# Moving the second modulation and the shift products of W1 into the first steps of a fused transformer block

## Chip, cores and metric

One core of one Trainium2 chip. The metric is the device time of one execution in microseconds, lower is better. Engines are called as in the profile: PE (TensorE matmul), PEld (its weight loads), DVE (VectorE), ACT (ScalarE), POOL (GpSimd), SP (the engine that issues the DMAs here). A name such as L1203 is line 1203 of the kernel before.

## What is computed

A transformer block with adaptive modulation on 32 sequences of 128 tokens and 144 features, 16 heads of 9 features, all in float32:

```
mod = silu(c) @ Wa + ba                       # 32 x 864
sh1, sc1, g1, sh2, sc2, g2 = split(mod, 6)    # 32 x 144 each, one row a sequence
x = x + g1 * attn(ln(x) * (1 + sc1) + sh1)    # causal, 16 heads, projections Wq Wk Wv Wp
x = x + g2 * mlp(ln(x) * (1 + sc2) + sh2)     # 144 -> 576 -> 144, silu, W1 b1 W2 b2
```

Layer normalisation has no weights of its own; its mean and variance go over the 144 features.

## The kernel before

**Stages.** The prologue loads everything, computes the first modulation (sh1, sc1), and brings the first sequences to the point where their scores can be formed. Then come 36 steps of the attention, one sequence a step, as a software pipeline: in step b the PE works on the scores of sequence b, the scores by key of b-1 and b-2, the products with the values of b-2, the output projection of b-3, and the query, key and value projection of b+2. After the last step 16 pairs of sequences go through the MLP. The functions `sequences(eng, step)` unroll the first eight steps, loop over the middle and unroll the last twelve; each engine has its own `step(i, u, behind, more)`, in which `behind` is the number of steps already done, up to 4, so that `behind == 0` marks step 0 alone. The order of the calls within `step` is the order of that engine's work; engines only meet in semaphores (`wait_ge`, `then_inc`).

**What a step does.** PE: `mask_scores` (L1145) writes the mask into two banks, `scores_by_query` (L1157) adds the scores, `maxima` on DVE (L860) takes the row maxima, `maxima_parts` on POOL splits them, `transpose_m` on PE (L1170) turns them, `evacuate_mT` on ACT (L630) copies them out and `place_maxima` on SP (L288) sends them into the operand `qkT`. Then `scores_by_key` (L1184) forms scores less maxima, `exponentials` on ACT (L639) writes P, POOL clears the upper triangle, `weigh` on PE (L1203) multiplies by the values. `front_x` (L1106, L1107) turns the normalised input of b+3, `scale_y` on ACT (L589, L590) and on DVE (L830, L832) applies the modulation, `front_qkv` (L1123 to L1129) projects, `evacuate_high` on ACT (L613) and `residuals` on DVE (L846, L850) split q and k into bfloat16 parts, `split` on POOL finishes the stack, and `turn` on SP (L298) starts the DMA transpose whose result is `qkT`.

**The shift terms.** The shift row of a modulation enters through the weights: the PE multiplies the shift by the weight matrix (`times_weights`, L1102 and L1103), and DVE places the 32 result rows, split in a high and a low part, in spare rows of `wqkv_rest` (prologue) or `w1_rest` (`place_shift2`, L960 and L962). For W1 it takes two products of 288 columns (`shift_weights(0)` and `(1)`), both into bank 2, so the second waits for `place_shift2(0)`. Before the change they stand in steps 0 and 1.

**The second modulation** (sh2, sc2) and the gates (g1, g2) stand at the end of the PE's prologue, in `gate_modulation` (L1088, L1089) and `second_modulation` (L1067 to L1079): 12 products, partly with the condition as the stationary operand and 144 columns of Wa moving, partly the other way round. ACT copies the results out ahead of its step 0 (L673, `evacuate_shift`, `evacuate_scale`).

**Statistics of the input.** DVE takes `bn_stats` (L769) of the sequences in four groups (0 to 1, 2 to 7, 8 to 15, 16 to 31), then `variance` (L782 to L792), ACT the square root (`deviation`, L564), DVE `inverse_deviation` (L801 to L815). Group 3 and the variance of groups 2 and 3 stand at the end of DVE's prologue, ahead of the first maxima; the inverse stands at the end of DVE's step 0. The square root in ACT's step 0 is the last one; behind it ACT loads the table of the exponential (L709).

**Unread products.** `keep_busy(10)` (L1050) issues ten products of the identity with itself into bank 4, which nothing reads, while the PE waits for the second sequence's `scale_y`.

Of the kernel before, what the change touches and what calls it, by code (L numbers as in the profile page):

```python
# [15 lines left out]
NB, T, D = 32, 128, 144  # L16
# [48 lines left out]
def build(nc, x, cond, Wq, Wk, Wv, Wp, bp, W1, b1, W2, b2, Wa, ba, out):  # L65
    gates_dram = nc.dram_tensor("gates", [NB, 2 * D], F32, kind="Internal").ap()
    ctx = ExitStack()
    with ctx:
# [30 lines left out]
        def flat(ap):  # L99
# [25 lines left out]
        wat_a = [sb(f"wat_a{n}", [128, TAIL]) for n in range(2)]  # L125
        wat_b = [sb(f"wat_b{n}", [KB + 1, TAIL]) for n in range(2)]
# [60 lines left out]
            "mod_mm shift2_mm mod2_mm gates_mm scale_ev0 scale_ev1 shift_ev0 shift_ev1 gates_ev shift_mm0 shift_mm1 shift_high shift_placed0 shift_placed1 "  # L187
# [41 lines left out]
        def _(sp):  # L229
# [77 lines left out]
            def step(i, u, behind, more):  # L307
# [42 lines left out]
        def _(pool):  # L350
# [37 lines left out]
            def tail_columns(n):  # L388

                tail = slice((3 * n + 1) * D + KA, (3 * n + 2) * D)  # L390
                g.tensor_copy(wat_a[n][:, :].rearrange("p (r c) -> p r c", c=KB),
                              wa_a[:, tail].unsqueeze(1).to_broadcast([KA, 4, KB]))
                g.tensor_copy(wat_b[n][:, :].rearrange("p (r c) -> p r c", c=KB),
# [3 lines left out]
            tail_columns(0)  # L397
# [26 lines left out]
            pool.wait_ge(s["wa2_in"], 48)  # L424
            tail_columns(1)

# [123 lines left out]
        def _(act):  # L550
# [122 lines left out]
            a.copy(gates[:, :, :], bank[B_TOK][0:NB, 0:2 * D].rearrange("p (n d) -> p n d", n=2)).then_inc(s["gates_ev"], 1)  # L673
            act.wait_ge(s["mod2_mm"], 1)
            evacuate_shift(1, bank[B_MOD2])
            evacuate_scale(1, bank[B_MOD2], 256)

            def step(i, u, behind, more):
# [20 lines left out]
                if has(-1, behind, more):  # L699
# [50 lines left out]
        def _(dve):  # L750
# [14 lines left out]
            def first_statistics(n, lo, hi):  # L765

                dve.wait_ge(s[f"x_in{n}"], 16)
# [156 lines left out]
            normalize(2, 0, "t_ready", "xT_done")  # L924
            normalize(3, 1, "t_ready", "xT_done")
# [115 lines left out]
        def _(pe):  # L1041
# [31 lines left out]
            def scale_by_column(dst, at, first, n, name):  # L1073

                mmul(dst[:, at:at + NB], wa_a[:, first:first + KA], condT[:, 0, :], start=True, stop=False)
                mmul(dst[:, at:at + NB], wa_b[:, first:first + KA], condT[0:KB + 1, 1, :], start=False, stop=True)
# [310 lines left out]
```

## Time and profile before

| | us |
|---|---|
| median of 3 runs | 302.76 |
| lowest and highest of them | 302.4, 305.22 |
| the profiled execution | 303.17 |
| its span, first to last instruction | 301.2 |
| around the span | 1.97 |

The time of a run is the device time; the span is what the trace covers, and all starts below count from its first instruction. In a timeline row the first number is the start, the second the length from the start of the first to the end of the last of the merged instructions, the rest engine, line, operation, output and inputs, shapes and count. In the chain of waits each row is a piece of the chain, with its start and length.

### The profile page before, as it was taken

The page shows a single profiled execution, that of the slowest core. Times are in us where ns is not written, and L with a number is a line of the kernel's source. Part 1 is how long each engine was busy: PE and PEld are TensorE (multiplying, and loading weights), DVE is VectorE, ACT ScalarE, POOL GpSimd, SP SyncE. Part 2 cuts the span into 40 slices and gives each one's busy share as a digit, 9 for nine tenths or more (in the row PEclk, how much of TensorE's full clock was granted, in tenths as well). Part 3 has the DMA queues.
Part 4 walks back from the last instruction along what each step waited for, and adds up shares of the span by engine and source line. Part 5 has one row for each costly group of instructions (what it writes and reads, how often), then busy time and mean ns, then how long its engine had stood idle before and what let it go on. Part 6 is the DMA issues. An engine that isn't in the chain of part 4 may idle for free.

```text
span 301.2 us, 11839 instructions
## 1 busy us (share of the span) xinstructions
PE 280.5 (93%) x3584; PEld 226.3 (75%) x3584; DVE 218.9 (73%) x632; ACT 226.4 (75%) x612; POOL 198.0 (66%) x492
## 2 busy tenths in 40 slices
PE   5898989999998999999999997887899999999995
PEld 3455557777776777777777775665799999999995
DVE  7789678898987988989888897985385535445340
ACT  5253578999998999999999996756857667575753
POOL 7434188999998999999999898876634232323221
PEclk9996599999999999999999999999999999999999
DMA  3995348758759456475665674731113223231322
GB/s 81 275 213 111 71 82 93 138 98 124 120 101 143 86 108 129 91 137 102 113 123 96 133 104 87 102 73 15 32 41 68 52 53 65 43 74 39 76 42 59
DMA packets 88243, 28.56 MB, mean 95 GB/s; under 512 B 70048, under 2 KB 87891, under 8 KB 88212
## 3 DMA queue, kind: packets, MB, share of 16 engines
q1 hardware_dynamic: 88212, 28.17, 50.6%
q8 instruction: 16, 0.26, 0.4%
q14 instruction: 15, 0.12, 0.1%
HBM read 8.73 MB, written 2.40 MB: 37 GB/s over the span
## 4 chain that ended last, share of the span: by engine, by line
PE 58%; DVE 12%; issue 9%; POOL 9%; ACT 6%; DMA 3%; POOLq 1%; SPq 1%; ACTq 1%; DVEq 0%
PE bank L1347 13%; PE bank L1203 6%; PE bank L1330 3%; PE bank L1332 3%; PE bank L1333 3%; PE bank L1331 3%; PE bank L1145 3%; PE bank L1184 3%; ACT stack L613 3%; PE bank L1228 3%; POOL P L449 3%; DVE mx L860 2%; DMA qkT<-stack 2%; ACT P L639 2%; PE bank L1157 2%
## 5 line engine op out<-in xcount | busy, mean ns | idle before, releaser
L860 DVE TENSOR_REDUCE mx<-bank 128x4 f32<-128x512 f32 x128 | 82.1, 683 | 9.5 <-PE bank L1157 9.5
L639 ACT ACTIVATE P<-bank 128x512 f32<-128x512 f32 x128 | 72.6, 593 | 11.0 <-PE bank L1184 10.9
L449 POOL TENSOR_SCALAR_AFFINE_SELECT P<-P 128x512 f32<-128x512 f32 x128 | 78.6, 637 | 3.0 <-ACT P L639 2.9
L733 ACT ACTIVATE hT<-bank,b1c 128x256 f32<-128x256 f32 (+1 forms) x80 | 36.3, 474 | 27.5 <-PE bank L1333 27.5
L1347 PE MATMUL bank<-w,hT 128*128 128x144 f32 (+1 forms) x320 | 41.9, 286 | 0.0
L613 ACT CAST stack<-bank 128x432 bf16<-128x432 f32 x64 | 30.6, 532 | 14.9 <-PE bank L1129 14.1
L1347 PEld LDWEIGHTS bank<-w,hT 128*128 128x128 f32 (+1 forms) x320 | 40.2, 190 | 0.0
L412 POOL COPY tn<-tn 128x32 f32<-128x32 f32 x64 | 13.7, 214 | 35.8 <-DVE tn L821 33.0
L1203 PE MATMUL bank<-P,vx 128*20 128x128 f32 (+1 forms) x1024 | 34.3, 274 | 1.3 <-issue 0.3
L529 POOL TENSOR_TENSOR xr<-xr,gated 128x144 f32 (+1 forms) x32 | 15.7, 497 | 26.6 <-DVE gated L1015 26.0
L1203 PEld LDWEIGHTS bank<-P,vx 128*20 128x20 f32 (+1 forms) x1024 | 25.4, 95 | 7.7 <-issue 3.0
L821 DVE TENSOR_SCALAR tn<-xr,rstd,nmr 128x144 f32 (+1 forms) x36 | 11.4, 351 | 26.8 <-PE bank L1107 26.7
L590 ACT ACTIVATE zrest<-bank,chosen,scaleT 128x128 fp32r<-128x128 f32 x64 | 29.2, 456 | 0.0
L1145 PE MATMUL bank<-ident,mask 64*128 64x256 bf16 x256 | 27.2, 279 | 1.2 <-DVE mx L860 1.2
L830 DVE SCALAR_TENSOR_TENSOR zl<-bank,scaleT,zh 128x128 fp32r<-128x128 f32 x64 | 22.0, 343 | 8.0 <-ACT zrest L590 7.7
L1184 PE MATMUL bank<-qkT 56*128 56x128 bf16 (+1 forms) x512 | 25.6, 219 | 1.6 <-DMA qkT<-mT 0.8
L1157 PE MATMUL bank<-qkT 56*128 56x128 bf16 (+1 forms) x512 | 26.7, 220 | 0.3 <-DMA qkT<-stack 0.3
L440 POOL TENSOR_TENSOR stack<-resid,stack 128x288 bf16<-128x288 f32 x32 | 23.4, 730 | 2.7
L1330 PE MATMUL bank<-zh,w_hi 128*128 128x256 f32 x80 | 24.0, 300 | 0.0
L589 ACT ACTIVATE zh<-bank,scaleT 128x128 fp32r<-128x128 f32 x64 | 23.4, 366 | 0.7 <-PE bank L1107 0.7
L1184 PEld LDWEIGHTS bank<-qkT 56*128 56x128 bf16 (+1 forms) x512 | 16.1, 94 | 10.3 <-issue 7.1
L460 POOL CAST mm<-mx 128x8 bf16<-128x8 f32 x64 | 12.7, 199 | 15.2 <-DVE mx L860 14.5
(160 smaller groups left out, 700.1 us busy)
## 6 DMA issues: line engine op xcount, KB each, us to landing
bcg<-gates SPq DMA_DIRECT2D x64, 72.0 KB, 2.9
out<-xr SPq DMA_DIRECT2D x15, 144.0 KB, 2.7
xr<-in_x SPq DMA_DIRECT2D x1, 1152.0 KB, 7.1
qkT<-mT SPq DMA_DIRECT2D x64, 4.0 KB
xr<-in_x SPq DMA_DIRECT2D x1, 576.0 KB, 4.9
w<-in_L_cond_W SPq DMA_DIRECT2D x2, 288.0 KB
qkT<-stack SPq DMA_TRANSPOSE x32, 4.3
xr<-in_x SPq DMA_DIRECT2D x1, 432.0 KB, 3.6
```

The costliest lines, as they stand in the source:

```text
L449: g.affine_select(out=part, in_=part, compare_op=ALU.is_ge, fill=0.0, base=0, pattern=[[0, HH // 2], [1, 128]], channel_multiplier=-1).the ...
L590: a.activation(zrest[p][:, cols], src[:, 128:256], ACT.Identity, bias=chosen[:, one], scale=scaleT[n][:, 1, one]).then_inc(s[ready], 1)
L613: last = a.copy(high_slots(p, w), src.unsqueeze(2).to_broadcast([128, H, 3, HD]))
L639: a.activation(P[p][h][:, n * HH // 2:(n + 1) * HH // 2, :], bank[ST_BANK[n]][:, :].rearrange("p (h t) -> p h t", t=128), ACT.Exp, scale=S ...
L733: a.activation(hT[q][0:n, c, :], bank[h_bank(j)[c]][0:n, 0:256], ACT.Silu, bias=b1c[0:n, c:c + 1]).then_inc(s["silu_done"], 1)
L860: v.tensor_reduce(mx[:, h, n * HH // 2:(n + 1) * HH // 2], bank[k][:, :].rearrange("p (h t) -> p h t", t=128), AX.X, ALU.max)\
L1145: mmul(bank[k][:, :].rearrange("p (h t) -> p h t", t=128)[:, :, 64 * half:64 * half + 64], mask[rows, half, :], ident2[rows, :].unsqueeze( ...
L1157: last = mmul(bank[k][:, c * 128:(c + 1) * 128], operand(u, 0, head), operand(u, 1, head), start=False, stop=True, skip_group_check=True)
L1184: last = mmul(bank[ST_BANK[n]][:, c * 128:(c + 1) * 128], operand(u, 1, head), operand(u, 0, head), start=True, stop=True)
L1203: last = mmul(bank[B_CTX][32 * c:32 * c + rows, h * 128:(h + 1) * 128], vx[u][:, head, 0:rows], P[p][h][:, n * HH // 2 + c, :], start=(e = ...
L1330: mmul(dst, w1_hi[:, f], zh[q][:, :], start=True, stop=False)
L1347: last = mmul(bank[5 + t][:, 0:D], hT[q][0:n, c, t * 128:(t + 1) * 128], w2[0:n, c, :], start=(c == 0), stop=(c == FC - 1))
```

## The change

DVE, ACT, PE, POOL and SP all change, in the prologue and in steps 0 to 3 alone. The last two arguments of `scale_by_column` and the buffers `wat_a`, `wat_b` lose their second copy; `mod2` is a new buffer of 32 rows.

```diff
@@ SP, step
+                if has(0, behind, more):
+                    place_maxima(i, u, 0)
                 if behind == 0:
                     sp.wait_ge(s["gates_ev"], 1)
                     sp.dma_start(gates_dram.rearrange("b (n d) -> b n d", n=2), gates[:, :, :])...
-                if has(0, behind, more):
-                    place_maxima(i, u, 0)
@@ POOL, prologue
-            pool.wait_ge(s["wa2_in"], 48)
-            tail_columns(1)
@@ ACT, prologue
             deviation(2, GROUPS[1], GROUPS[2])
+            act.wait_ge(s["norm_ready"], 4)
+            normalize1(0, 2)
             evacuate_high(0, 1)
             scale_y(0, 2)
-            act.wait_ge(s["gates_mm"], 1)
-            a.copy(gates[:, :, :], ...)
-            act.wait_ge(s["mod2_mm"], 1)
-            evacuate_shift(1, bank[B_MOD2])
-            evacuate_scale(1, bank[B_MOD2], 256)
+            normalize1(0, 3)
+            def later_modulation():
+                act.wait_ge(s["gates_mm"], 1)
+                a.copy(gates[:, :, :], ...).then_inc(s["gates_ev"], 1)
+                act.wait_ge(s["mod2_mm"], 1)
+                src = bank[B_MOD2][0:NB, :]
+                a.copy(mod2[:, 0:D + KA], src[:, 0:D + KA])
+                a.copy(mod2[:, D + KA:D + KA + TAIL]..., src[:, D + KA:2 * D]...).then_inc(s["mod2_ev"], 1)
+            def modulation_by_column():
+                act.wait_ge(s["mod2_T"], 1)
+                part = [bank[B_MOD2][:, 2 * D + k * NB:2 * D + (k + 1) * NB] for k in range(4)]
+                for c, k in ((0, KA), (1, KB)):
+                    last = a.copy(shiftT[1][0:k, c, :]..., part[c][0:k, :]...)
+                last.then_inc(s["shift_ev1"], 1)
+                a.add(scaleT[1][:, 0, :], part[2], 1.0)
+                a.add(scaleT[1][0:TAIL, 1, :], part[3][0:TAIL, :], 1.0).then_inc(s["scale_ev1"], 1)
@@ ACT, step
                     evacuate_mT(*later(i, u, -1), 1)
+                if behind == 1:
+                    modulation_by_column()
                 if has(2, behind, more):
                     evacuate_high(*later(i, u, 2))
...
-                if has(-1, behind, more):
+                if has(-1, behind, more) and behind > 1:
                     exponentials(*later(i, u, -1), 0, 0)
...
                     scale_y(*later(i, u, 3))
+                if behind == 1:
+                    deviation(3, GROUPS[2], NB)
+                    a.activation(table[:, :], cond_silu[:, D:D + 1], ACT.Exp)
+                    exponentials(*later(i, u, -1), 0, 0)
                 if has(-1, behind, more):
                     exponentials(*later(i, u, -1), 0, 1)
                 if behind == 0:
-                    deviation(3, GROUPS[2], NB)
-                    a.activation(table[:, :], cond_silu[:, D:D + 1], ACT.Exp)
+                    later_modulation()
+                if behind == 3:
+                    act.wait_ge(s["norm_ready"], 6)
@@ DVE, prologue
-            normalize(2, 0, "t_ready", "xT_done")
-            normalize(3, 1, "t_ready", "xT_done")
             first_statistics(2, GROUPS[2], GROUPS[3])
             residuals(0, 1)
             scale_y(0, 2)
-            first_statistics(3, GROUPS[3], NB)
-            dve.wait_ge(s["stats"], 4)
-            variance(st1, GROUPS[2], NB)
+            first_statistics(3, GROUPS[3], GROUPS[3] + 5)
@@ DVE, step
-                if has(2, behind, more) and behind > 0:
+                if has(2, behind, more) and behind > 1:
                     scale_y(*later(i, u, 2))
+                if behind == 3:
+                    place_shift2(1)
...
                     maxima(i, u, 0)
+                if behind == 0:
+                    first_statistics(3, GROUPS[3] + 5, GROUPS[3] + 8)
+                if behind == 1:
+                    dve.wait_ge(s["stats"], 6)
+                    variance(st1, GROUPS[2], NB)
...
                 if behind == 0:
+                    scale_y(*later(i, u, 3))
+                    first_statistics(3, GROUPS[3] + 8, NB)
+                if behind == 2:
                     inverse_deviation(3, GROUPS[2], NB, 0)
                     place_shift2(0)
-                if behind == 1:
-                    place_shift2(1)
-                if behind == 2:
+                if behind == 3:
                     w1_low_tail()
@@ PE, prologue
-            def gate_modulation():
-            def second_modulation():
...
+            def later_modulation():
+                pe.wait_ge(s["wa2_in"], 48)
+                for k, first, step, name in ((B_TOK, 2 * D, 3 * D, "gates_mm"), (B_MOD2, 3 * D, D, "mod2_mm")):
+                    dst = bank[k][0:NB, 0:2 * D].rearrange("p (n d) -> p n d", n=2)
+                    cols = [[step, 2], [1, D]]
+                    mmul(dst, condT[:, 0, :], view(wa_a, first, cols), start=True, stop=False)
+                    mmul(dst, condT[0:KB + 1, 1, :], view(wa_b, first, cols, KB + 1), start=False, stop=True)\
+                        .then_inc(s[name], 1)
+            def modulation_by_column():
+                pe.wait_ge(s["mod2_ev"], 1)
+                at = 0
+                for k, n in enumerate((KA, KB, KA, TAIL)):
+                    last = tr(bank[B_MOD2][0:n, 2 * D + k * NB:2 * D + (k + 1) * NB], mod2[:, at:at + n], ...)
+                    at += n
+                last.then_inc(s["mod2_T"], 1)
...
             front_x(0, 1)
-            keep_busy(10)
+            keep_busy(5)
             front_qkv(0, 1)
             front_x(0, 2)
-            gate_modulation()
-            second_modulation()
+            keep_busy(8)
             pe.wait_ge(s["vconsts"], 2)
             pe.wait_ge(s["mask_ready"], 1)
-            pe.wait_ge(s["wp_in"], 48)
@@ PE, step
                     scores_by_query(i, u, 0)
+                if behind == 1:
+                    modulation_by_column()
...
                     front_x(*later(i, u, 3))
-                if behind in (0, 1):
-                    shift_weights(behind)
+                if behind == 0:
+                    later_modulation()
+                if behind in (1, 2):
+                    shift_weights(behind - 1)
...
+                if behind == 3:
+                    pe.wait_ge(s["wp_in"], 48)
                 if has(-3, behind, more):
                     project(*later(i, u, -3))
```

## Rows read from the trace of the kernel before

**Rows 1.** Page, part 1: busy time, share of span, instructions.
```profile
PE 280.5 (93%) x3584; PEld 226.3 (75%) x3584; DVE 218.9 (73%) x632; ACT 226.4 (75%) x612; POOL 198.0 (66%) x492
```

**Rows 2.** Windows: length, busy PE, PEld, DVE, ACT, POOL (count); clock, DMA, GB/s.
```profile
23.00:24.00 1.00, 1.00 (x8) 0.71 (x6) 1.00 (x6) 0.00 (x0) 1.00 (x3) 1.00 0.79 179
...
25.00:26.00 1.00, 0.66 (x2) 0.66 (x3) 0.96 (x6) 0.20 (x2) 0.00 (x0) 0.68 1.13 215
...
39.00:40.00 1.00, 1.00 (x17) 0.59 (x18) 0.41 (x1) 0.35 (x2) 1.00 (x1) 1.00 0.02 3
```

**Rows 3.** Chain of waits in order of time: start, length, what.
```profile
22.51 3.37 DVE st L769 x16
...
32.26 0.47 DVE w_rest L960
...
43.38 0.10 DVE resid L846
...
44.21 1.20 DVE mx L860 x2
...
46.87 0.46 PE bank L1123
...
47.72 0.20 PE bank L1129
...
49.54 1.07 PE bank L1203 x32
...
51.30 0.32 PE bank L1145 x4
...
56.53 0.32 PE bank L1145 x4
```

**Rows 4.** Timeline of PE, end of the prologue and start of step 0.
```profile
15.57 3.79 PE L1050 MATMUL bank<-identb 128*128 128x512 bf16 x10
...
20.30 0.43 PE L1088 MATMUL bank<-wa_a,condT 128*32 128x144 f32 x2
...
24.35 0.39 PE L1145 MATMUL bank<-ident,mask 64*128 64x256 bf16 x4
```

**Rows 5.** SP: first DMA transpose, timeline row, and its time to landing.
```profile
18.41 2.93 SPq L298 DMA_TRANSPOSE qkT<-stack  x1
...
DMA to landing us min/median/max: 5.7/5.7/5.7
```

**Rows 6.** Timeline of PE: shift products of step 0, starts of steps 2, 3.
```profile
29.70 1.17 PE L1102 MATMUL bank<-w,shiftT 128*128 128x288 f32 x2
...
30.80 1.32 PE L1103 MATMUL bank<-w_tail,shiftT 16*128 16x288 f32 x2
...
39.49 0.39 PE L1145 MATMUL bank<-ident,mask 64*128 64x256 bf16 x4
...
44.86 0.28 PE L1145 MATMUL bank<-ident,mask 64*128 64x256 bf16 x1
```

**Rows 7.** Timeline of ACT: square root, table; copies of the modulation; step 1.
```profile
24.45 0.27 ACT L568 COPY shiftT<-bank 128x128 f32<-128x128 f32 x1 [2.21 <-PE bank L1079]
...
24.86 0.17 ACT L574 ACTIVATE scaleT<-bank 64x32 f32<-64x32 f32 x1
...
30.56 0.22 ACT L564 ACTIVATE sd<-var 128x24 f32<-128x24 f32 x1
...
32.09 0.20 ACT L709 ACTIVATE table<-cond_silu 32x1 f32<-32x1 f32 x1
...
35.75 0.96 ACT L613 CAST stack<-bank 128x432 bf16<-128x432 f32 x2 [2.14 <-PE bank L1129]
...
38.61 0.57 ACT L639 ACTIVATE P<-bank 128x512 f32<-128x512 f32 x1
```

**Rows 8.** Timeline of DVE: first and last of the five of inverse_deviation.
```profile
30.81 0.30 DVE L801 RECIPROCAL guess<-sd 128x24 f32<-128x24 f32 x1 [0.32 <-ACT sd L564]
...
31.80 0.18 DVE L813 SCALAR_TENSOR_TENSOR nmr<-mean_sum,rstd 128x24 f32<-128x24 f32 x1
```

More of the change, by code:

```diff
@@ L124, in build @@
         wa_b = sb("wa_b", [KB + 1, 6 * D])
-        wat_a = [sb(f"wat_a{n}", [128, TAIL]) for n in range(2)]
-        wat_b = [sb(f"wat_b{n}", [KB + 1, TAIL]) for n in range(2)]
+        wat_a = sb("wat_a", [128, TAIL])
+        wat_b = sb("wat_b", [KB + 1, TAIL])
+        mod2 = sb("mod2", [NB, D + KA + TAIL])
         table = sb("table", [NB, 1])
@@ L669, in _ @@
             deviation(2, GROUPS[1], GROUPS[2])
+            act.wait_ge(s["norm_ready"], 4)
+            normalize1(0, 2)
             evacuate_high(0, 1)
             scale_y(0, 2)
-            act.wait_ge(s["gates_mm"], 1)
-            a.copy(gates[:, :, :], bank[B_TOK][0:NB, 0:2 * D].rearrange("p (n d) -> p n d", n=2)).then_inc(s["gates_ev"], 1)
-            act.wait_ge(s["mod2_mm"], 1)
-            evacuate_shift(1, bank[B_MOD2])
-            evacuate_scale(1, bank[B_MOD2], 256)
+            normalize1(0, 3)
+            def later_modulation():
+                act.wait_ge(s["gates_mm"], 1)
+                a.copy(gates[:, :, :], bank[B_TOK][0:NB, 0:2 * D].rearrange("p (n d) -> p n d", n=2))\
+                    .then_inc(s["gates_ev"], 1)
+                act.wait_ge(s["mod2_mm"], 1)
+                src = bank[B_MOD2][0:NB, :]
+                a.copy(mod2[:, 0:D + KA], src[:, 0:D + KA])
+                a.copy(mod2[:, D + KA:D + KA + TAIL].rearrange("p (r c) -> p r c", c=KB),
+                       src[:, D + KA:2 * D].unsqueeze(1).to_broadcast([NB, 4, KB])).then_inc(s["mod2_ev"], 1)
+            def modulation_by_column():
+                act.wait_ge(s["mod2_T"], 1)
+                part = [bank[B_MOD2][:, 2 * D + k * NB:2 * D + (k + 1) * NB] for k in range(4)]
+                for c, k in ((0, KA), (1, KB)):
+                    last = a.copy(shiftT[1][0:k, c, :].rearrange("p (r n) -> p r n", n=NB),
+                                  part[c][0:k, :].unsqueeze(1).to_broadcast([k, 4, NB]))
+                last.then_inc(s["shift_ev1"], 1)
+                a.add(scaleT[1][:, 0, :], part[2], 1.0)
+                a.add(scaleT[1][0:TAIL, 1, :], part[3][0:TAIL, :], 1.0).then_inc(s["scale_ev1"], 1)
             def step(i, u, behind, more):
@@ L765, in first_statistics @@
             def first_statistics(n, lo, hi):
-                dve.wait_ge(s[f"x_in{n}"], 16)
+                if lo == GROUPS[n]:
+                    dve.wait_ge(s[f"x_in{n}"], 16)
                 for b in range(lo, hi):
@@ L1071, in shift_by_column, with scale_by_column @@
                 mmul(dst[0:KB, 128:256], wa_b[:, tail], c[1], start=False, stop=True).then_inc(s[name], 1)
-            def scale_by_column(dst, at, first, n, name):
-                mmul(dst[:, at:at + NB], wa_a[:, first:first + KA], condT[:, 0, :], start=True, stop=False)
-                mmul(dst[:, at:at + NB], wa_b[:, first:first + KA], condT[0:KB + 1, 1, :], start=False, stop=True)
-                pe.wait_ge(s["wat_ready"], n + 1)
-                mmul(dst[0:TAIL, at + NB:at + 2 * NB], wat_a[n][:, :], condT[:, 0, :], start=True, stop=False)
-                mmul(dst[0:TAIL, at + NB:at + 2 * NB], wat_b[n][:, :], condT[0:KB + 1, 1, :], start=False, stop=True)\
+            def scale_by_column(dst, first, name):
+                mmul(dst[:, 0:NB], wa_a[:, first:first + KA], condT[:, 0, :], start=True, stop=False)
+                mmul(dst[:, 0:NB], wa_b[:, first:first + KA], condT[0:KB + 1, 1, :], start=False, stop=True)
+                pe.wait_ge(s["wat_ready"], 1)
+                mmul(dst[0:TAIL, NB:2 * NB], wat_a[:, :], condT[:, 0, :], start=True, stop=False)
+                mmul(dst[0:TAIL, NB:2 * NB], wat_b[:, :], condT[0:KB + 1, 1, :], start=False, stop=True)\
@@ L1080, in scale_by_column @@
                     .then_inc(s[name], 1)
-            def gate_modulation():
+            def later_modulation():
                 pe.wait_ge(s["wa2_in"], 48)
-                for n in range(2):
-                    cols = slice((3 * n + 2) * D, (3 * n + 3) * D)
-                    dst = bank[B_TOK][0:NB, n * D:(n + 1) * D]
-                    mmul(dst, condT[:, 0, :], wa_a[:, cols], start=True, stop=False)
-                    last = mmul(dst, condT[0:KB + 1, 1, :], wa_b[:, cols], start=False, stop=True)
-                last.then_inc(s["gates_mm"], 1)
@@ L1092, in second_modulation @@
-            def second_modulation():
-                shift_by_column(bank[B_MOD2], 3 * D, "shift2_mm")
-                scale_by_column(bank[B_MOD2], 256, 4 * D, 1, "mod2_mm")
+                for k, first, step, name in ((B_TOK, 2 * D, 3 * D, "gates_mm"), (B_MOD2, 3 * D, D, "mod2_mm")):
[4 more added lines that the diff above has]
+                        .then_inc(s[name], 1)
@@ L1097, in _ @@
+            def modulation_by_column():
+                pe.wait_ge(s["mod2_ev"], 1)
+                at = 0
+                for k, n in enumerate((KA, KB, KA, TAIL)):
+                    last = tr(bank[B_MOD2][0:n, 2 * D + k * NB:2 * D + (k + 1) * NB], mod2[:, at:at + n],
+                              identf[0:NB, 0:NB])
+                    at += n
+                last.then_inc(s["mod2_T"], 1)
             shift_by_column(bank[2], 0, "mod_mm")
-            scale_by_column(bank[1], 0, D, 0, "mod_mm")
+            scale_by_column(bank[1], D, "mod_mm")
```

12 lines of the change are left out of this document (6 added, 6 removed).

## Prediction

> **What bounds the kernel now.** I read the page's first part, then the windows, then the chain of waits, then the timelines of each engine from 15 to 57 us. The reader is to see in the page that PE is the busiest engine by far, 93% of the span [rows 1]. The chain of waits shows where that is not so: at the start of the scores. There it runs over DVE, whose 16 statistics of the last group take 3.37 us from 22.51 and stand ahead of the first maxima, and then alternates between PE, ACT and DVE; from 49.5 on it is nearly all PE, and a step costs 56.53 - 51.30 = 5.23 us [rows 3]. Step 0 starts at 24.35 [rows 4], step 2 at 39.49, step 3 at 44.86 [rows 6], step 4 at 51.30 [rows 3]. The first two steps take 15.1 us together, nearly three times a later one. The windows give a reason: the granted clock is 1.00 until 25 us, falls within the window from 25 (mean 0.68, so after 0.36 of it), is 0.5 (1.2 of 2.4 GHz) after that and is back at 39 [rows 2]: 13.7 us at the lower level. Before the fall PE was busy without a gap by its records (1.00 of the window from 23) [rows 2], but with the narrow products of the second modulation. Since PE sets the pace from step 4 on, the question is when step 4 starts; whatever that moves, the time moves by. The sum is made against the profiled execution, 303.17 us, of which 1.97 lie around the span; it stands 0.4 above the median of 302.76, and I carry differences over unchanged.
>
> **The change part by part.**
>
> *Prologue.* On PE the 12 products from 20.30 to 24.35 go, 4.05 us [rows 4], and so do five of the ten unread ones; eight come in. Ten took 3.79 us [rows 4], so the 13 that are left take 13 x 0.38 = 4.9 at most; from 15.57, with the projection of the second sequence (46.87 to 47.92, 1.05 us [rows 3]) and 1.5 for its neighbours and a wait for the normalised sequence 2, now on ACT, PE is at step 0 by 23.1. That gains little, because the first scores need the first DMA transpose: issued at 18.41, landed 5.7 us later, at 24.1 [rows 5], and nothing ahead of it changes. So the queries of step 0 start at 24.1 where masks started at 24.35 and queries 0.2 after them: 0.4 us. The unread products are hidden by this wait; without it they would cost up to 3.0. DVE does five statistics (3.37/16 = 0.21 each) from 22.5 at the latest and is free at 23.6, also before the scores. ACT's two normalisations and POOL's two copies less lie in idle time. The move on SP lets the first maxima pass the write of the gates; the third transpose now queues behind that write, and has some 7 us until its scores. The later wait for Wp finds it long loaded.
>
> *Step 0.* Queries at 24.1, the first maxima 0.4 later (a group of four products takes 0.39 [rows 4]) at 24.5, two reductions 1.2 us [rows 3], 25.7. Masks and queries of the second half and two transposes on PE, 0.3 a group [rows 6], 1.0: 26.7. Then the four wide products. No row shows them, but they move 288 columns with 128 and with 17 rows, as the shift products did with 128 and 16: 29.70 to 32.12, 2.42 us a pair at the lower clock [rows 6], so 1.21 a pair at the higher. The bounds are 2.4 for both pairs, and 4.05 as for the old twelve; I take 2.4, since the shape is that of the shift rows. PE is through at 29.1.
>
> *Step 1.* ACT copies the results as they did before, 24.45 to 25.03, 0.58 [rows 7]. PE's four small transposes and the hand-overs have no row; between nothing and 1.4, I take 0.9 (two records of 0.43 [rows 4]). Copies by column 0.58 more: 31.2. Behind them on ACT stand the evacuation, normalisation, scaling and the two exponentials that took 35.75 to 39.18, 3.43 us, before, and now among them the root and the table load, 30.56 to 32.29, 1.73 [rows 7], which step 0 hid before. That ends at 36.3. PE's key scores of step 2 wait for the second exponential, and its queries stand behind them: 36.6. DVE in that time does maxima, three statistics, residuals (0.83 [rows 3]), maxima, a scaling (two operations of 0.3, as [rows 8]) and eight statistics, free at 30.6; then maxima, variance (six of about 0.2 [rows 8]), residuals, maxima and scaling, free at 35.5. So ACT is last here, not DVE, and DVE waits 1.5 us for the scores of step 2.
>
> *Step 2, the added wait.* The second shift product stands on PE ahead of `weigh` and shares its bank with the first, so it waits for `place_shift2(0)`. That placing began at 32.26 before, in step 0 of DVE, and was done well ahead of need [rows 3]; now it is the last thing DVE does in step 2. Scores at 37.0; the projection of sequence 4 behind the queries, 1.05, its evacuation 0.96 [rows 7]: 39.0; residuals 0.83, maxima 1.2, `inverse_deviation` 30.81 to 31.98, 1.17 [rows 8], placing two times 0.47 [rows 3], 1.0 with the hand-over: 43.2. PE has done its other work of the step by 39.1 and idles 4.1 us; queued behind it are `weigh` and all of step 3, and ACT's next context copy waits for those. Then the product 1.2 and `weigh` 1.07 [rows 3]: step 3 starts at 45.5, against 44.86 before, 0.6 later.
>
> *Step 3.* It took 6.44 us before, with `w1_low_tail` in DVE's way ahead of the scaling. That work now stands at the end of DVE's step; the second placing has come in ahead of the maxima, but beside PE's `weigh`. Bounds 5.23 and 6.44; I take 5.23, since DVE is ahead of PE by then. Step 4 at 50.7 against 51.30.
>
> *Sum with the clock high throughout*: -0.6 us. All the earlier steps won is given back in one wait.
>
> *The clock.* An idle PE for 4.1 us is a reason for a fall. The cost lies between nothing and half of the 13.7 us that the lower level lasted before, 6.8. I take a quarter of that stretch, 3.4 us, of which PE-bound work loses half, 1.7: in step 3 PE has work without a break, which it had not in the old stretch. The row of the old fall shows PE busy by its records when it came, so a gap is not the only way to lose the clock [rows 2]. The Trainium skill (TensorE: Matmul & The Clock Gate, "HAM oscillation — how this bites in real kernels") says that a wait between two bursts of matmuls can bring the half rate back, so that the next burst starts slow; it speaks against this change at step 2. No row of before shows a fall after a gap. By that page the sum would hold the loss, by the row alone it need not.
>
> *Forecast*: -0.6 + 1.7 = +1.1, that is 304.3 beside the profiled execution and 303.9 beside the median.
>
> **Rivals.** (1) *Slower: the clock falls as early as before.* PE waits for the transpose from about 22 to 24.1, and after it comes only one score group and a projection. Then steps 0 and 1 run at the lower level, as the old ones did in 15.1 us; from 24.1 that puts the start of step 2 at 39.2 and its queries near 40.2 instead of 36.6, +3.6, and the wait in step 2 stays: -0.6 + 3.6 = +3.0, and with a second fall +4.7, middle 306.6. For it: the old fall came without any gap. Against: eight full products run right before, and the narrow ones are gone. It decides where the granted clock is still 1.00 at 27 us or not.
> (2) *The clock stays high all through, the wait in step 2 included*: -0.6, 302.2. For it: the work around the wait is wide; against: 4.1 us idle.
> (3) *Faster: DVE, not ACT, sets step 2.* If ACT's stretch of step 1 is shorter because its records overlap more than those I took, the queries are there when DVE is free at 35.5 (-1.5), the evacuation of the projection moves up with them so that DVE doesn't wait for it (-0.8), and the clock stays high: -0.6 - 2.3 = -2.9, 299.9. For it: DVE's own work is the smaller sum in steps 1 and 2; against: the table load and the root have rows of their own and nothing to hide in.
> That the change doesn't do what it says is in these: the first maxima come at 24.5 and not at 27.0 (22.51 + 3.37 + the variance's 1.1), yet the steps behind them need not.
>
> **How the numbers follow.** Forecast 0.42, rival 1 0.28, rival 2 0.18, rival 3 0.12. A measurement of this kernel can tell about 1% from no change, 3.0 us: below 299.7 and above 305.8. Faster by more than that: half of rival 3 and a little of the forecast's and rival 2's lower side, 0.06 + 0.07 = 0.13. Slower: most of rival 1, 0.24, and 0.06 of the forecast, where the fall costs twice what I took: 0.30. The rest is within 1%: 0.57. The range goes from 300.6, which leaves out rival 3, to 307.6, which holds rival 1 with most of a second fall; the likeliest case alone has 302.2 to 306.
>
> **What would show each step.** Right: first queries at 24.1; four wide products of 2.4 us in all; the queries of step 2 at 36.6, released by the exponential; a gap of about 4 us on PE ahead of L1102's second pair, released by the placing; a granted clock that falls there and is back in step 3; step 4 near 52.4 (50.7 + 1.7). Wrong: a granted clock of 0.5 between 25 and 36, which makes rival 1; a PE gap in step 2 below 2 us or queries before 35.5, which make rival 3; or a step of another length than 5.23 after step 4, which no part of this sum has.

## The result and the profile after

| | before | after |
|---|---|---|
| median of 4 runs, us | 302.94 | 310.87 |
| lowest and highest | 302.4, 305.22 | 309.77, 312.88 |
| profiled execution, its span | 303.17, 301.2 | 309.77, 308.1 |

The ratio is 1.0242, 95% interval 1.0191 to 1.0293: the change makes the kernel 2.4% slower. The forecast was 303.9, range 300.6 to 307.6. Executions of one kernel spread by up to 2.7%, with mean granted clocks from about 0.94 to 1.00, and the ratios leave out those that lie over 1.5% above their kernel's fastest. Below, a line number belongs to the kernel whose row is shown; the changed kernel's lines lie some 37 to 41 higher on PE than before's.

The timeline of PE in the changed kernel: first queries, the wait of step 2 and what comes behind it (start, length, then the idle time ahead and its releaser in brackets).

```profile
23.85 0.40 PE L1194 MATMUL bank<-qkT 64*128 64x128 bf16 x8 [1.50 <-DMA qkT<-stack]
...
36.44 0.40 PE L1221 MATMUL bank<-qkT 56*128 56x128 bf16 x8 [1.38 <-ACT P L637]
...
44.08 1.33 PE L1139 MATMUL bank<-w,shiftT 128*128 128x288 f32 x2 [4.42 <-DVE w_rest L985]
45.33 1.32 PE L1140 MATMUL bank<-w_tail,shiftT 16*128 16x288 f32 x2
46.59 1.92 PE L1240 MATMUL bank<-P,vx 128*20 128x128 f32 x32
48.44 0.61 PE L1182 MATMUL bank<-ident,mask 64*128 64x256 bf16 x4
...
54.97 0.39 PE L1182 MATMUL bank<-ident,mask 64*128 64x256 bf16 x4
```

The queries of step 0 start at 23.85, when the DMA transpose has landed, against 24.57 before, and PE stands at step 2's key scores from 35 us, waiting for the exponential. Then it waits 4.42 us for the first placing, and what comes behind runs at half speed: `weigh` takes 1.92 us instead of 1.07, the shift products 2.5 (44.08 to 46.59) instead of the 1.2 of the sum. Step 3 starts at 48.44, against 44.86 before [rows 6], step 4 at 54.97, against 51.23. The windows of the same kernel (length, busy PE, PEld, DVE, ACT, POOL, then the granted clock, DMA share, GB/s):

```profile
24.00:25.00 1.00, 1.00 (x12) 0.74 (x8) 0.72 (x2) 0.00 (x0) 0.31 (x1) 1.00 0.73 144
41.00:42.00 1.00, 0.00 (x0) 0.00 (x0) 0.90 (x5) 0.23 (x1) 0.67 (x4) 0.69 0.08 21
...
47.00:48.00 1.00, 1.00 (x26) 0.82 (x20) 0.62 (x2) 0.00 (x0) 0.00 (x0) 0.50 0.00 0
50.00:51.00 1.00, 1.00 (x4) 0.94 (x4) 1.00 (x2) 0.72 (x3) 0.64 (x1) 0.50 0.00 0
51.00:52.00 1.00, 1.00 (x10) 0.66 (x11) 0.33 (x2) 0.30 (x1) 0.47 (x3) 0.69 0.00 0
...
188.00:189.00 1.00, 1.00 (x5) 0.79 (x4) 0.00 (x0) 0.15 (x1) 1.00 (x3) 0.58 0.42 79
190.00:191.00 1.00, 1.00 (x18) 0.68 (x13) 0.97 (x3) 0.15 (x1) 0.94 (x3) 0.50 0.19 48
```

The old fall at 25 [rows 2] is gone. The clock now falls within the window from 41 (mean 0.69, so at 41.4), in the middle of the wait, to 1.2 GHz, and is back at 2.4 within the window from 51 (mean 0.69, so at 51.6): 10.2 us, 7.5 of them with PE at work without a break from 44.08. There is a second fall at 188.2, for 3.4 us, behind a wait of step 28. It is for the parts of the maxima, which POOL makes behind its first guess of an inverse root (1.66 us from 185.49):

```profile
187.63 0.23 PE L1207 MATMUL bank<-identb,mm 128*128 128x128 bf16 x1 [2.15 <-POOL mm L460]
```

Before has that wait too (1.98 us), and there the clock stayed at 1.00 behind it. The chain of waits (start, length, what) says what held the placing, and what is late in step 4:

```profile
33.84 1.28 ACT L728
...
41.89 0.56 DVE rstd L837
42.48 0.56 DVE nmr L840
43.06 0.47 DVE w_rest L983
43.56 0.47 DVE w_rest L985
...
54.81 0.75 DVE w_rest L973
55.59 0.27 DVE zl L857
```

The table load (L728) is on the chain of step 1. The last two operations of `inverse_deviation` take 0.55 us each where they took 0.18 [rows 8]; POOL's triangle selection runs beside them (1.22 us from 41.77), where POOL had nothing before. The Trainium skill (GPSIMD Engine Reference, "Key points") says that GpSimd contends with VectorE instructions that have two SBUF inputs, which both have; the trace agrees, and experiment 8 shows one of the two without POOL's selection beside it, at 0.18 us again. And `w1_low_tail` (54.81) now stands ahead of the scaling of step 4, which takes 5.63 us (60.60 - 54.97) instead of 5.24.

**Where the 6.9 us of span come from**, by the starts of the steps after and before: 3.7 up to step 4 (54.97, 51.23), 0.4 in step 4 (60.60, 56.47), 0.1 in the steps up to 28 (184.51, 180.30), 1.3 in step 28 (193.50, 187.95), none to step 31 (204.24, 198.71), and 1.4 from there to the end, 103.9 us instead of 102.5. This is the account of the fastest of the four executions; the others had mean clocks of 0.976, 0.967 and 0.965 instead of 0.977. The last share is in the MLP, where no line is changed. Its first products (256 columns), before and then after:

```profile
251.45 0.28 PE L1331 MATMUL bank<-zl,w_hi 128*128 128x256 f32 x1
251.57 0.28 PE L1332 MATMUL bank<-zh,w_lo 128*128 128x256 f32 x1
...
253.55 0.28 PE L1333 MATMUL bank<-zrest,w_rest 128*128 128x256 f32 x1
```
```profile
257.61 0.28 PE L1372 MATMUL bank<-zl,w_hi 128*128 128x256 f32 x1
257.73 0.28 PE L1373 MATMUL bank<-zh,w_lo 128*128 128x256 f32 x1
...
259.76 0.28 PE L1374 MATMUL bank<-zrest,w_rest 128*128 128x256 f32 x1
```

Their starts lie 18 products apart in either fence: 2.10/18 = 0.117 us a product before, 2.15/18 = 0.119 after, with the clock at 1.00 and PE busy in both. Over all pairs it is 0.117 to 0.118 before and 0.119 to 0.120 after.

### The profile page after: what moved, and what is told of

Same layout as the page of the kernel before. It is cut to its first block, busy times and chain, and to the rows that moved or that the text cites. A ratio compares the mean times of both kernels' runs of the same rounds, so it can differ in the third digit from the quotient of the medians.

```text
span 308.1 us, 11823 instructions
## 1 busy us (share of the span) xinstructions
PE 281.2 (91%) x3575; PEld 225.7 (73%) x3575; DVE 219.0 (71%) x630; ACT 228.0 (74%) x616; POOL 197.2 (64%) x490
## 4 chain that ended last, share of the span: by engine, by line
PE 61%; DVE 11%; issue 8%; ACT 8%; POOL 5%; DMA 4%; SPq 1%; POOLq 1%; ACTq 0%; DVEq 0%
PE bank L1388 13%; PE bank L1240 7%; PE bank L1221 4%; DVE mx L887 3%; PE bank L1371 3%; PE bank L1182 3%; PE bank L1265 3%; PE bank L1373 3%; PE bank L1372 3%; PE bank L1374 3%; ACT stack L611 3%; DMA qkT<-mT 3%; ACT P L637 2%; PE bank L1194 2%; PE bank L1207 2%
## 5 line engine op out<-in xcount | busy, mean ns | idle before, releaser
L1240 PE MATMUL bank<-P,vx 128*20 128x128 f32 (+1 forms) x1024 | 35.1, 279 | 1.4 <-issue 0.3
L848 DVE TENSOR_SCALAR tn<-xr,rstd,nmr 128x144 f32 (+1 forms) x34 | 10.7, 351 | 27.9 <-PE bank L1144 27.9
L588 ACT ACTIVATE zrest<-bank,chosen,scaleT 128x128 fp32r<-128x128 f32 x64 | 29.1, 454 | 0.0
L1221 PE MATMUL bank<-qkT 56*128 56x128 bf16 (+1 forms) x512 | 25.8, 220 | 3.0 <-ACT P L637 2.0
L1194 PE MATMUL bank<-qkT 64*128 64x128 bf16 (+1 forms) x512 | 26.5, 219 | 1.5 <-DMA qkT<-stack 1.5
L1373 PE MATMUL bank<-zh,w_lo 128*128 128x256 f32 x80 | 22.6, 282 | 0.0
```

Source lines behind the costliest of these rows:

```text
L1194: last = mmul(bank[k][:, c * 128:(c + 1) * 128], operand(u, 0, head), operand(u, 1, head), start=False, stop=True, skip_group_check=True)
L1221: last = mmul(bank[ST_BANK[n]][:, c * 128:(c + 1) * 128], operand(u, 1, head), operand(u, 0, head), start=True, stop=True)
L1240: last = mmul(bank[B_CTX][32 * c:32 * c + rows, h * 128:(h + 1) * 128], vx[u][:, head, 0:rows], P[p][h][:, n * HH // 2 + c, :], start=(e = ...
L1373: mmul(dst, w1_lo[:, f], zh[q][:, :], start=False, stop=False)
```

## The experiments

The main theory was that the added wait in step 2 costs its own length and then the clock behind it. Rivals were that the clock falls for another cause, that the order on DVE and ACT sets the steps whatever the clock does, and, for the MLP, that the addresses moved.

**1. The wait taken away.** DVE places the first shift rows at the start of step 2, ahead of all else.

```diff
-                if behind == 3:
-                    place_shift2(1)
+                if behind in (2, 3):
+                    place_shift2(behind - 2)
...
                     inverse_deviation(3, GROUPS[2], NB, 0)
-                    place_shift2(0)
```

> The changed kernel with one call moved: DVE places the first half of the shift of W1 at the start of its step 2 and not at the end. Theory A (the wait of PE for that placing in step 2, and the low clock that it brings, are the loss): the gap of 4.4 us on PE ahead of the second shift product goes, the granted clock stays 1.00 between 36 and 56 us, step 4 starts near 48.5 instead of 54.97, and the time is 301 to 304. Theory B (DVE's own work sets the pace of steps 2 and 3, and the gap on PE is only its shadow): the placing costs DVE the same 1 us elsewhere, step 3 starts at 46 or later, the time is 307 or more.

Median of 4 runs 307.11 us, beside 304.98 of the kernel before on that chip. The four split: 303.96 and 305.62 at mean clocks of 0.98, 308.6 and 308.82 at 0.96, too few for a ratio. In the profiled execution (305.62) the wait is gone and step 4 starts 4.9 us earlier than in the changed kernel:

```profile
50.11 0.39 PE L1181 MATMUL bank<-ident,mask 64*128 64x256 bf16 x4
```

The clock still falls, at 37.1 behind the 1.4 us wait for the exponential, for 3.4 us, again in step 28 (183.9 to 187.3) and at the turn to the MLP (207.8 to 211.2). So the wait was the largest cost of the prologue, and it was not the only place where the clock is lost.

**2. The wait kept, PE kept at work in it.** 72 unread products of 128 columns ahead of the second shift product.

```diff
                 else:
+                    pe.wait_ge(s["mT_ev"], 5)
+                    for _ in range(72):
+                        mmul(bank[B_CTX][:, 384:512], identb[:, :], identb[:, :], start=True, stop=True)
                     pe.wait_ge(s["shift_placed1"], 1)
```

> The changed kernel with 72 unread products of 128 columns on PE inside the wait, so that the wait stays and PE is busy in it. Theory A, split in two: if the low clock behind the gap is half of the loss, the clock stays 1.00, the second shift product still starts near 44.1, step 4 starts near 51.3 instead of 54.97, and the time is 305 to 307. If the clock costs little beside the wait, step 4 starts at 54 and the time stays at 309 to 311.

Median 307.36, ratio 1.0151 (1.007 to 1.0233). Step 4 starts at 52.83 instead of 54.97. The windows show the fall of the other wait, the one for the exponential, and none behind the filled one:

```profile
35.00:37.00 2.00, 0.63 (x14) 0.38 (x16) 0.40 (x2) 1.73 (x5) 1.92 (x4) 1.00 0.50 97
...
38.00:40.00 2.00, 2.00 (x20) 1.33 (x20) 0.75 (x2) 1.18 (x5) 1.48 (x4) 0.50 0.32 59
...
41.00:50.00 9.00, 8.87 (x145) 7.41 (x147) 6.88 (x17) 3.69 (x12) 3.39 (x8) 1.00 0.41 64
```

The second shift product starts at 45.12 here and not at 44.1 as expected. 0.3 us of that were there from the start, as the first queries came at 24.14; the rest the low stretch has put on the way to the placing.

**3. The eight unread products taken out** of the end of the prologue (`keep_busy(8)` left out, nothing else).

> The changed kernel without the eight unread products ahead of step 0. If they hold the clock over the wait for the first transpose: the granted clock falls near 25 as in the kernel before, steps 0 and 1 get 3 us longer, and the time is 312 to 315. If the clock stays without them: the time is that of the changed kernel, 309 to 311, and the step starts are the same within 0.3 us.

Median 311.55, ratio 1.0224 (1.0165 to 1.0283), which is the changed kernel's own. In the profiled execution, the longest at 317.03, the clock fell at 23.7, within a wait of 3.44 us for the first transpose. But it fell there with the eight too, in the profiled execution of experiment 6 (315.43), which has the changed kernel's instructions and only 1.59 us of that wait:

```profile
26.00:35.00 9.00, 9.00 (x47) 3.85 (x45) 6.54 (x24) 3.47 (x14) 2.46 (x8) 0.50 0.44 84
```

So what the eight are worth can't be told from these runs, and the early fall of rival 1 did come in an execution of the changed kernel's instructions.

**4. The kernel before with the same eight** behind its second modulation.

> The kernel before with eight unread products behind the narrow products of the second modulation, nothing else. If the low clock from 25 to 39 us cost the kernel before its first steps: the clock stays 1.00, step 4 starts at 48 to 49 instead of 51.30, and the time is 299 to 301. If DVE's statistics set the first steps: step 4 starts within 0.5 us of 51.3 and the time is 302 to 304.

Median 303.78, ratio 0.9991 (0.9954 to 1.0027), no difference. In the profiled execution the fall came 7 us later, within the window from 32, and lasted to 46.1, with step 4 at 52.26 instead of 51.23. It came within a wait of 1.86 us on PE: filling one place moved the fall to the next. The two executions with the highest mean clock, 0.988, took 303.57 and 303.75 us, and one at 0.977 took 303.68, so in this order a higher clock alone shows no gain.

**5. Both waits of step 2 filled**, with the changed kernel's order as it is: experiment 2, and 22 unread products ahead of the key scores that wait for the exponential.

```diff
                     mask_scores(i, u, 0)
+                if behind == 2:
+                    pe.wait_ge(s["mT_ev"], 3)
+                    for _ in range(22):
+                        mmul(bank[B_CTX][:, 384:512], identb[:, :], identb[:, :], start=True, stop=True)
```

> The changed kernel with its order as it is and PE kept at work in both waits of step 2: 22 unread products of 128 columns ahead of the key scores that wait for the exponentials, 72 ahead of the second shift product. This is the case that the prediction called the clock high throughout. By its sum step 3 starts at 45.5 and step 4 at 50.7; the run with only the second wait filled had 47.48 and 52.83, with a low clock from 37.4 to 40.3. Theory: granted 1.00 from 14 us to past step 4, step 3 at 45.5 to 46.2, step 4 at 50.7 to 51.5, and 305 to 306.5 us with the slower MLP products and one later fall still in it. Rival, the clock falls for another cause than the wait (the kind of work): it is low near 37 again and step 4 stays near 52.8.

Median 307.37, ratio 1.0113 (1.0067 to 1.0159). The profiled execution (304.86) has the clock at 1.00 in every window. Its PE timeline, and one window:

```profile
34.99 1.40 PE L1289 MATMUL bank<-identb 128*128 128x128 bf16 x22
...
39.72 4.19 PE L1345 MATMUL bank<-identb 128*128 128x128 bf16 x72
44.06 0.75 PE L1139 MATMUL bank<-w,shiftT 128*128 128x288 f32 x2
...
46.42 0.39 PE L1182 MATMUL bank<-ident,mask 64*128 64x256 bf16 x4
...
51.76 0.39 PE L1182 MATMUL bank<-ident,mask 64*128 64x256 bf16 x4
```
```profile
180.00:190.00 10.00, 7.62 (x128) 5.92 (x120) 7.64 (x25) 6.95 (x20) 8.70 (x18) 1.00 0.39 74
```

The second shift product starts at 44.06, as in the changed kernel (44.08), so only the clock differs from there. That prices it: step 4 at 54.97 with 10.2 us low, 51.76 with none, so 3.2 us, 0.31 for each microsecond at the lower level. In experiment 2, with 3.4 us low, step 4 came at 52.83, 1.1 us late, of which 0.3 go to its later first queries; the other 0.8 are 0.23 for each. Executions of this one kernel agree: five at a mean clock of 0.999 took 304.86 to 305.92 us, two at 0.981 took 308.82 and 308.92, and three at 0.971 and 0.972 took 311.74 to 311.89.

**6. The addresses put back.** The new tile of 832 bytes goes to the end, spare tiles fill its place, so every operand lies where it lay before.

```diff
         wat_a = sb("wat_a", [128, TAIL])
+        sb("spare_a", [128, TAIL])
         wat_b = sb("wat_b", [KB + 1, TAIL])
-        mod2 = sb("mod2", [NB, D + KA + TAIL])
+        sb("spare_b", [KB + 1, TAIL])
...
         gated2 = [sb(f"gated2{t}", [128, D]) for t in range(2)]
+        mod2 = sb("mod2", [NB, D + KA + TAIL])
```

> The changed kernel with one thing put back that no part of the sum looked at: the SBUF addresses. The changed kernel gives the tile of the wide products 832 bytes more per partition than the two tiles that it drops, so that every tile behind it, the operands of the MLP's first products among them, lies 832 bytes higher. Here that tile stands at the end and two spare ones fill its place; no instruction changes. In the changed kernel these products (256 columns) start 0.120 us after one another, in the kernel before 0.117, and a pair of the MLP takes 5.29 to 5.36 us instead of 5.24. Theory A, it is the addresses: 0.117 again, pairs of 5.23 to 5.26, some 1.0 to 1.3 us less in all, 308.5 to 309.0 where the changed kernel's first execution took 309.77; the prologue and the fall of the clock in step 2 stay. Theory B, it is something else of the run (the chip, the layout of the program): 0.120 stays, and the time with it.

**7. The kernel before with its addresses moved** up by the same 832 bytes.

```diff
         wat_b = [sb(f"wat_b{n}", [KB + 1, TAIL]) for n in range(2)]
+        sb("spare", [NB, 208])
```

> The other side of the same question: the kernel before with a spare tile of 832 bytes per partition behind its four, so that all later tiles lie where the changed kernel has them; no instruction changes. Theory A (addresses): the MLP's first products go from 0.117 to 0.120 us, a pair from 5.24 to 5.29 or more, and the time up by some 1.0 to 1.3 us. Theory B: 0.117 and the time of the kernel before.

The MLP's products, first of 6 (13 starts apart), then of 7 (14 apart), both in stretches at full clock:

```profile
253.03 0.28 PE L1374 MATMUL bank<-zl,w_hi 128*128 128x256 f32 x1
...
254.56 0.28 PE L1375 MATMUL bank<-zh,w_lo 128*128 128x256 f32 x1
```
```profile
253.42 0.28 PE L1332 MATMUL bank<-zl,w_hi 128*128 128x256 f32 x1
...
255.10 0.28 PE L1334 MATMUL bank<-zrest,w_rest 128*128 128x256 f32 x1
```

1.53/13 = 0.118 with the old addresses in the changed kernel, 1.68/14 = 0.120 with the new ones in the kernel before. So the addresses make nearly all of the difference, in both directions. The time does not show it well. Experiment 6 gave 311.0, ratio 1.0229 (1.0177 to 1.0281), and experiment 7 303.58, ratio 1.001 (0.9978 to 1.0043); 0.8 us lie below their spread. By the trace of 7, from step 31 (200.41) to the end (303.7) it takes 103.3 us instead of 102.5, so 0.8 of the 1.4 us. The other 0.6 stay open: in the changed kernel pairs alternate between 5.29 and 5.36 us, the longer ones at the end of PE's loop, and with the old addresses between 5.25 and 5.33, where the pairs of the kernel before take 5.23 to 5.26 there. One pair, at the end of the loop's second round, takes 5.62 (5.59 with the old addresses), 5.31 before.

**8. All of it in one kernel:** experiment 1, the 22 products of experiment 5, the old addresses, `inverse_deviation` behind the first maxima of step 2 instead of at its end, `w1_low_tail` in step 28 instead of step 3.

> All that the runs so far point to, in one kernel, on top of the changed one: the first placing at the start of DVE's step 2 (as in the run with the placing first), 22 unread products of 128 columns in PE's wait for the exponentials of step 2 (so that the clock need not fall there), the addresses of before, the inverse deviation of the last group in the idle time behind the first maxima of step 2, and the low tail of W1 moved from step 3 to step 28, where DVE idles 1.7 us. If the clock is what cost: granted 1.00 from 14 us until the wait of step 28 at the earliest, step 3 at 41.5 to 42.5, step 4 at 47.5 to 49 (before 51.23), products of the MLP at 0.117, and 299 to 302.5 us, so 1% faster than before; a fall in step 28 or at the turn to the MLP adds 1 to 2 us each. Rival: the time of these steps is set by ACT and DVE whatever the clock; then step 4 stays at 50.1 as with the placing first alone.

Median 304.39, ratio 0.9989 (0.9946 to 1.0031): no difference from before, with executions from 301.62 to 308.31. Step 4 starts at 48.93 and takes 5.24, as before, now that `w1_low_tail` is out of its way. In the profiled execution (303.13) the clock fell twice, at 25.0 behind the 2.06 us wait for the first transpose, and in step 28. POOL's selection ends here between the last two operations of `inverse_deviation`:

```profile
40.14 0.67 POOL L449 TENSOR_SCALAR_AFFINE_SELECT P<-P 128x512 f32<-128x512 f32 x1
...
40.35 0.50 DVE L839 SCALAR_TENSOR_TENSOR rstd<-error,guess 128x24 f32<-128x24 f32 x1
40.88 0.18 DVE L842 SCALAR_TENSOR_TENSOR nmr<-mean_sum,rstd 128x24 f32<-128x24 f32 x1
```

The one beside it takes 0.50 us, the one behind it 0.18.

**9. The three waits that were left, filled too**, in the kernel of experiment 8.

```diff
-            keep_busy(8)
+            keep_busy(14)
...
+                if more == 3:
+                    pe.wait_ge(s["mT_ev"], 2 * NB - 9)
+                    pe.wait_ge(s["ctxT_ev"], NB - 6)
+                    for _ in range(30):
+                        mmul(bank[B_CTX][:, 384:512], identb[:, :], identb[:, :], start=True, stop=True)
                 if has(-1, behind, more):
                     transpose_m(*later(i, u, -1), 1)
+                if more == -1:
+                    pe.wait_ge(s["mT_ev"], 2 * NB)
+                    for _ in range(12):
+                        mmul(bank[B_CTX][:, 384:512], identb[:, :], identb[:, :], start=True, stop=True)
```

> The kernel with the placing moved, the wait for the exponentials filled and the addresses of before, and now unread products in the three waits that are left where the clock fell in one run or another: 14 of 512 columns instead of 8 ahead of step 0 (its queries wait for the first DMA transpose until 23.85; in that kernel's profiled run the clock was low from 25.0 to 28.8), 30 of 128 columns in the wait of step 28 (low from 182.0 to 185.8 there) and 12 at the turn to the MLP. Theory, the clock follows the waits: granted 1.00 from 14 us to the end, step 1 at 29.2 instead of 30.5, step 4 at 47.5 to 48.5, step 29 at 184.5 to 186 instead of 187.5, and 299.5 to 301.5 us; the executions of that kernel spread from 301.6 to 308.3, with granted clocks from 0.994 to 0.966, and here they should lie within 1.5 us. Rival, the falls come wherever they will, filled or not: the spread stays, and with it a median near 303 to 304.4.

Median of 9 runs 301.65, from 301.18 to 302.28; ratio 0.9931 (0.9905 to 0.9957), 0.7% faster than before, whose 20 runs on that chip went from 301.96 to 308.4. Mean clock 0.998 to 1.00 in every execution. Windows of the places where it fell elsewhere:

```profile
22.00:24.00 2.00, 1.67 (x11) 0.51 (x8) 1.04 (x5) 0.00 (x0) 1.92 (x4) 1.00 0.62 135
35.00:37.00 2.00, 1.95 (x38) 1.60 (x38) 1.27 (x4) 1.68 (x5) 1.92 (x4) 1.00 0.52 103
180.00:186.00 6.00, 4.84 (x79) 3.81 (x81) 4.18 (x12) 3.66 (x11) 5.67 (x15) 1.00 0.41 81
```

The spread is gone together with the falls in the filled waits; the time is just above the 299.5 to 301.5 that was expected. No run fills all the waits of the kernel before, so how much of the 0.7% is the order and how much the clock is not shown. Step 4 at 48.08 is 3.15 us ahead of before, and 1.2 of that are left at the end of the span: 0.8 go in steps 4 to 31, 1.1 from there on (103.6 us), where the pairs alternate as in experiment 6, with one of 5.59.

**10. One part alone**, in the kernel before: the first maxima ahead of the late statistics.

```diff
...
-            first_statistics(3, GROUPS[3], NB)
-            dve.wait_ge(s["stats"], 4)
-            variance(st1, GROUPS[2], NB)
+            first_statistics(3, GROUPS[3], GROUPS[3] + 5)
...
                     maxima(i, u, 0)
+                if behind == 0:
+                    first_statistics(3, GROUPS[3] + 5, GROUPS[3] + 8)
...
                 if behind == 0:
+                    first_statistics(3, GROUPS[3] + 8, NB)
+                    dve.wait_ge(s["stats"], 6)
+                    variance(st1, GROUPS[2], NB)
                     inverse_deviation(3, GROUPS[2], NB, 0)
```

> One part of the change alone, in the kernel before: five of the last sixteen statistics stand ahead of step 0, three behind its first maxima, eight behind its second, and the variance behind those; the second modulation stays on PE where it was. If the late statistics were what bound the start, the first maxima come at 24.9 instead of 26.9 and step 4 some 2 us earlier than 51.2, 301 us. If they only stood ahead of work that binds elsewhere (which I expect): the variance, the root and the table load come up to 1 us later than before, the low clock from 25 stays, step 4 at 50.5 to 52.2 and 302 to 304.5 us, no difference.

Median 306.23, ratio 1.0064 (1.0029 to 1.0099): slower, not the same. The timelines of DVE and PE, and a window:

```profile
24.81 1.29 DVE L861 TENSOR_REDUCE mx<-bank 128x4 f32<-128x512 f32 x2 [1.25 <-PE bank L1161]
...
32.65 0.18 DVE L793 TENSOR_SCALAR var<-var 128x24 f32<-128x24 f32 x1
```
```profile
35.97 0.73 PE L1127 MATMUL bank<-wqkv_hi,zh 128*128 128x432 f32 x1 [5.03 <-DVE zrest L833]
```
```profile
36.00:45.00 9.00, 8.94 (x56) 5.90 (x56) 5.84 (x12) 4.54 (x12) 5.33 (x11) 0.50 0.31 60
```

The first maxima come 2.1 us earlier (26.89 before), and the variance ends 5.8 us later (at 32.83, before 26.98). The root, the inverse, the placing and a scaling stand behind it, and PE waits 5.03 us for that scaling: its projection starts at 35.97, before at 33.90. Step 4 starts at 54.45, 3.2 us late. Moving the late statistics behind the maxima did not free steps 0 to 2; the variance that follows them binds when it is late. It explains 2.1 of the 3.2 us. In the rest the clock has a part that no run separates: it is low from 31.8 to 45.5, beyond the 39 of before [rows 2].

## Why the prediction was wrong

- *First queries at 24.1, wide products 2.4 us and through at 29.1, queries of step 2 at 36.6:* 23.85, 26.83 to 29.30, and 36.66. These steps hold, and with them rival 1's condition fails in the profiled execution: the clock is 1.00 in the window from 24 and stays so to 41. Rival 3 fails too, for DVE waits 2.04 us for those queries.
- *The added wait, 4.1 us, released by the placing:* 4.42 us, released by L985.
- *Placing done at 43.2, step 3 at 45.5, step 4 at 50.7 with the clock high:* experiment 5 has that case, with the product at 44.06, step 3 at 46.42, step 4 at 51.76. The sum is 1.1 us short. 0.7 of it are the two operations of 0.55 us that I took at 0.18, with POOL's selection beside them, which was not in the sum.
- ***The clock, the first step that failed:*** "I take a quarter of that stretch, 3.4 us, of which PE-bound work loses half, 1.7." The fall was placed rightly, but it lasted 10.2 us and cost 3.2. The reason I gave for a short one, that PE then has work without a break, is what the trace refutes: PE works without a break from 44.08, and the level is back only at 51.6. The rule of the Trainium skill that the prediction weighed (TensorE: Matmul & The Clock Gate, "HAM oscillation — how this bites in real kernels"), that a burst behind a wait starts slow, agrees with the 1.92 us of `weigh`. At 3.2 the forecast would have been 305.4, still 5.5 us below the measured median. The prediction also read the old fall as one without a gap, from the window that begins at 23. At that fall, at 25.4, the timeline of before has a short one:

```profile
25.34 0.69 PE L1123 MATMUL bank<-wqkv_hi,zh 128*128 128x432 f32 x1 [0.38 <-ACT vx L622]
```

- *"Since PE sets the pace from step 4 on, the question is when step 4 starts; whatever that moves, the time moves by", the second step that failed, and the dearer one:* 3.7 us at step 4 became 6.9 at the end. 0.4 is `w1_low_tail`, which I had seen move and not priced in step 4 (experiment 8: 5.24 without it); 1.3 is the fall in step 28, which experiments 5 and 9 don't have (the step takes 9.0 us here, 7.6 in experiment 5 and before); 1.4 is the MLP, of which 0.8 are the addresses of tiles that the diff moves by 832 bytes. Between the profiled executions the forecast was +1.1 and the measured difference +6.6: 1.1 of the 5.5 that are missing lie in the sum with the clock high, 1.5 in the clock at step 2, and 3.2 behind the start of step 4, less 0.3 around the span.
- *Rival 2, the clock high all through, 302.2:* with the clock held the order still costs more than before's. The best execution of experiment 5 takes 304.86, and its step 4 is 0.5 us later than before's, which had 13.7 us at the lower level.

Why a wait of the same length brings a fall in one execution and none in another is not settled. In step 28 the clock fell behind 2.15 and 2.17 us (the changed kernel, experiment 1) and not behind 1.98 and 2.29 (before, experiment 5); at the first transpose it fell behind 1.59 us (experiment 6) and not behind 1.77 and 1.79 (experiments 1 and 2). With these waits filled, the mean clock of nine executions was 0.998 or more.

## What to carry to other kernels

Price a wait that is put on PE by its length and by what runs behind it at half the clock: here 0.2 to 0.3 us for each microsecond at the lower level, which lasted 10.2 us behind a wait of 4.4 us and 3.4 us behind one of 1.4. Where a wait can't go, products into columns that nobody reads can hold the clock, but here only with every wait of the stretch filled: in experiment 4 the fall moved to the next wait. And when a change adds a tile, put it last in memory, or compare the distance of unchanged products before and after: the allocation is part of the diff.

## What the hardware showed that was not expected

- Two operands' addresses 832 bytes higher made products of 256 columns start 0.120 instead of 0.117 to 0.118 us apart, with nothing else changed (experiment 7). Which of the moved tiles does it was not tried.
- The clock came back 7.5 us after PE had begun to work without a break (44.08 to 51.6), 10.2 us after it fell. In the kernel before the low stretch took 13.7 us of mixed work [rows 2], and in experiments 1 and 2 3.4 us: its length is no constant.
- A clock that is held throughout is worth more in the spread than in the best time. Experiments 8 and 9 differ in unread products alone: their fastest executions took 301.62 and 301.18 us, their medians are 304.39 and 301.65, and the executions lie within 6.7 and 1.1 us.
